# Adaptive block, 32 sequences of 64: turn loops written out, self-attention probabilities divided before their transposes, value bias folded into the output bias

**Trace summary.** The page is one execution under the profiler, slowest core; times in us unless marked ns, Lnnn a source line. Parts: engine busy times, 40 slices in busy tenths (PEclk is TensorE's granted clock), DMA queues, the critical chain, the costliest instruction groups (busy, mean ns, idle before and its releaser), DMA issues.

```text
span 967.4 us, 16802 instructions
## 1 busy us (share of the span) xinstructions
PE 910.1 (94%) x5242; PEld 561.3 (58%) x5242; DVE 556.9 (58%) x1372; ACT 393.3 (41%) x1424; POOL 306.7 (32%) x325
## 2 busy tenths in 40 slices
PE   6799999989999999999999999999984998999996
PEld 2344444557666666576476576665752445748862
DVE  5489761427648548468367386484543664606950
ACT  2678872544534534435345445444221014702100
POOL 6400037374454553663553555430103000000000
PEclk9899999979999999999999999999996999999999
DMA  6654434036246246256265363450855532024310
GB/s 205 193 179 166 150 119 125 23 117 220 57 144 216 56 153 209 79 171 198 82 201 152 118 215 87 152 197 17 284 201 202 193 138 88 2 89 152 112 82 22
DMA packets 48548, 134.64 MB, mean 139 GB/s; under 512 B 16011, under 2 KB 16107, under 8 KB 41058
## 3 DMA queue, kind: packets, MB, share of 16 engines
q1 hardware_dynamic: 30848, 97.62, 29.1%
q0 software_dynamic: 12576, 23.64, 8.5%
q10 hardware_dynamic: 5042, 12.33, 3.8%
HBM read 128.75 MB, written 21.55 MB: 155 GB/s over the span
## 4 chain that ended last, share of the span: by engine, by line
PE 73%; DVE 6%; issue 3%; ACT 2%; DMA 1%; POOL 1%; DVEq 0%; POOLq 0%; ACTq 0%
PE bank L687 6%; PE bank L715 6%; PE bank L758 6%; PE bank L917 6%; PE bank L982 6%; PE bank L696 6%; PE bank L743 6%; PE bank L660 4%; PE bank L649 4%; PE bank L671 4%; PE bank L623 3%; PE bank L706 3%; PE bank L968 3%; PE bank L1004 3%; PE bank L637 2%
## 5 line engine op out<-in xcount | busy, mean ns | idle before, releaser
L586 PE MATMUL bank<-arena 128*128 128x512 f32 x256 | 116.5, 609 | 13.7 <-DMA arena<-in_w_qkv 7.2
L1117 ACT ACTIVATE arena<-arena 128x320 f32<-128x320 f32 x128 | 71.0, 557 | 105.3 <-DVE arena L1466 104.9
L586 PEld LDWEIGHTS bank<-arena 128*128 128x128 f32 x256 | 48.8, 196 | 71.3 <-issue 63.7
L1734 POOL DMA_INDIRECT arena<-kv_new,arena x80 | 79.8, 998 | 30.2 <-issue 23.3
L1466 DVE CUSTOM_DVE_ANT_0 arena<-bank,arena 128x320 f32<-128x320 f32 x128 | 58.2, 490 | 44.8 <-PE bank L649 28.3
L1734 POOL DMA_INDIRECT arena<-in_cache,arena x64 | 66.0, 1030 | 29.5 <-issue 15.7
L1123 ACT COPY arena<-bank 128x384 f32<-128x384 f32 x128 | 59.9, 481 | 36.5 <-PE bank L671 36.3
L1840 POOL DMA_INDIRECT out<-arena x2 | 2.0, 1007 | 216.6 <-DVE arena L1725 216.6
L1791 POOL TENSOR_TENSOR arena<-arena 128x512 f32<-128x512 f32 x16 | 25.3, 1584 | 129.7 <-DVE arena L1531 129.7
L687 PE MATMUL bank<-arena 128*128 128x256 f32 x256 | 60.9, 396 | 3.9 <-issue 3.2
L1773 POOL TENSOR_SCALAR arena<-arena 128x320 f32<-128x320 f32 x32 | 45.0, 1408 | 59.9 <-DVE arena L1466 56.4
(11 more groups left out here) (191 smaller groups left out, 1684.9 us busy)
## 6 DMA issues: line engine op xcount, KB each, us to landing
arena<-in_w_exp SPq DMA_DIRECT2D x32, 1024.0 KB, 8.3
xh_rows<-arena SPq DMA_DIRECT2D x16, 512.0 KB, 2.7
arena<-in_f_qkv SPq DMA_DIRECT2D x8, 1024.0 KB, 9.1
arena<-in_w_main ACTq DMA_DIRECT2D x10, 512.0 KB
arena<-in_x_t ACTq DMA_DIRECT2D x16, 256.0 KB, 3.0
kv_new<-arena SPq DMA_DIRECT2D x16, 256.0 KB, 2.1
q_turned<-arena SPq DMA_DIRECT2D x16, 256.0 KB, 2.4
arena<-q_turned SPq DMA_DIRECT2D x16, 256.0 KB, 2.9
```

The source lines that it names most:

```text
L586: mm = pe.matmul(bank[2 * u + part][:], x_in[:, u, k, :], w_qkv[:, k, 512 * part:512 * part + 512], start=(k == 0), stop=(k == KD - 1))
L1117: nc.scalar.activation(cols, cols, ACT.Exp, bias=neg_c[:, s % 4:s % 4 + 1], scale=-1.0, accum_out=sum_c[:, s % 4:s % 4 + 1]).then_inc(expe ...
L1734: return pool.indirect_dma_start(out=dst, out_offset=None, in_=table, in_offset=bass.IndirectOffsetOnAxis(ap=idx, axis=0), bounds_check=to ...
```

**Starting point.**

| | before |
|---|---|
| profiled execution | 969.18 us, span 967.4 us, granted TensorE clock 0.978 of full |
| TensorE busy | 910.1 us (94%) |
| VectorE busy | 556.9 us (58%) |
| ScalarE busy | 393.3 us (41%) |
| GpSimd busy | 306.7 us (32%) |
| TensorE in 300-384, 384-468, 468-552, 552-636 us | 82.36, 83.72, 82.20, 83.86 of 84 us |
| TensorE share of the chain that ended last | 73% |
| output transposes (L737), 64 of them | 9.3 us busy |
| value product of self-attention (L730), 512 instructions | 17.8 us busy |
| value bias on VectorE (L1515), 32 | 22.0 us busy |
| scaling of the value product on VectorE (L1574), 16 | 10.4 us busy |
| last turn: probability transposes, value product, output projection begin | 704.38, 709.66, 714.54 us |

**Computes.**

```python
# x: (32, 64, 512) f32
def cond(x):                  # grouped attention, 8 query heads on 4 key heads, over a cache and a window of 256
    ...
def attn(x):                  # self-attention, 16 heads of 32, causal, 64 positions a sequence
    q = (x @ Wq.T + bq) ; k = (x @ Wk.T + bk) ; v = (x @ Wv.T + bv)      # split into 16 heads of 32
    scores = einsum('bhqd,bhkd->bhqk', q, k) / sqrt(32), causal mask
    probs = softmax(scores)
    attn = einsum('bhqk,bhkd->bhqd', probs, v)
    return attn @ Wo.T + bo
def cond2(x, id): return x @ W[id] + b[id]        # one of 16 experts for each sequence
x = x + attn(cond(x))
x = x + ffn(cond2(x, id))     # router picks 8 rows of each sequence; attention and a gated FFN on these
```

**Patch.** The hardware loops over the turns become Python loops, so every instruction of turns 0 to 5 exists once for each turn, and waits compare with constants. In self-attention VectorE multiplies the 128x1024 probabilities by the inverse sums behind each sum; TensorE's transposes wait for that. The value product has its operands exchanged (values stationary, transposed probabilities moving), so its result stands with head dimensions on partitions; ScalarE copies it straight into the tile that the output projection reads. The scaling of the product and its transposes go. The value bias is no longer added to each tile: ScalarE copies the values, and the prologue computes bv @ Wo once, with four matmuls, and VectorE adds it to the output bias.

```diff
@@ tensor
             def turn_self_probs(d, j):
-                pe.wait_ge(sa_exp.sem, sa_exp.at(d, j + 1))
+                pe.wait_ge(sa_norm.sem, sa_norm.at(d, j + 1))
                 for h in range(HP):
                     mm = pe.transpose(bank[2 * j + h // 4][:, (h % 4) * P:(h % 4 + 1) * P], pa[:, j, h], ident)
...
             def weigh_self_values(d, j):
...
-                for h in range(HP):
-                    for b in range(2):
-                        mm = pe.matmul(bank[j][64 * b:64 * b + 64, h * T:(h + 1) * T], pa_t[:, j, h, b * T:(b + 1) * T],
-                                       va[:, j, b, h * T:(h + 1) * T], start=True, stop=True)
+                for b in range(2):
+                    for h in range(HP):
+                        mm = pe.matmul(bank[j][64 * (h % 2):64 * (h % 2) + 64, h // 2 * P + b * T:h // 2 * P + (b + 1) * T],
+                                       va[:, j, b, h * T:(h + 1) * T], pa_t[:, j, h, b * T:(b + 1) * T], start=True, stop=True)
                 mm.then_inc(pva.sem, 1)
-
-            def turn_outputs(d, j):
-                pe.wait_ge(oa_norm.sem, oa_norm.at(d, j + 1))
-                for c in range(4):
-                    mm = pe.transpose(bank[2 + j][:, c * P:(c + 1) * P], oa[:, j, c * P:(c + 1) * P], ident)
-                mm.then_inc(oa_tr.sem, 1)
...
                     scores(d + 1, 6)
                     weigh_values(d + 1, 4)
-                turn_outputs(d, 0)
-                turn_outputs(d, 1)
                 if ahead >= 1:
                     turn_probs(d + 1, 5, 5)
                 project_outputs(d, u, 0)
...
             fold(2, (2, 3, 0, 1), (1,), (2, 3))
             pe.wait_ge(folded_dve, 2)
+            for k in range(KD):
+                mm = pe.matmul(bank[1][:], bv[:, k * P:(k + 1) * P], w_a_o[:, k, :], start=(k == 0), stop=(k == KD - 1))
+            mm.then_inc(folded, 1)
             fold(2, (2, 3, 0, 1), (2,), (0, 1))
...
-            with pe.Fori(0, (TURNS - 2) // 2) as i:
+            for i in range((TURNS - 2) // 2):
                 for u in range(2):
                     turn(i * 2 + u, u, 2)
@@ scalar
+            def copy_values(d, j):
+                act.wait_ge(va_done.sem, va_done.at(d, j + 1))
+                for r in range(2):
+                    rows_r = slice(64 * r, 64 * r + 64)
+                    ins = nc.scalar.copy(va[rows_r, j].rearrange("p b (h r d) -> p b h r d", r=2, d=AHD)[:, :, :, r, :],
+                                         bank[2 + j][rows_r, :].rearrange("p (b h d) -> p b h d", b=2, d=AHD))
+                ins.then_inc(va_cop.sem, 1)
...
                 nc.scalar.activation(pa[:, 1], pa[:, 1], ACT.Exp).then_inc(sa_exp.sem, 1)
+                copy_values(d, 0)
                 if ahead >= 1:
                     copy_keys(d + 1, 1, (0, 1), (2,))
+                copy_values(d, 1)
+                if ahead >= 1:
                     copy_probs(d + 1, 6)
...
                     exp_scores(d + 1, 10)
                     exp_scores(d + 1, 11)
+                for j in range(PT):
+                    act.wait_ge(pva.sem, pva.at(d, j + 1))
+                    nc.scalar.copy(oa_t[u][:, j].rearrange("p k n -> p (k n)"), bank[j][:]).then_inc(oa_cop.sem, 1)
+                if ahead >= 1:
                     copy_outputs(d + 1, 1 - u, 4)
-                for j in range(PT):
-                    act.wait_ge(oa_tr.sem, oa_tr.at(d, j + 1))
-                    nc.scalar.copy(oa_t[u][:, j].rearrange("p k n -> p (k n)"), bank[2 + j][:]).then_inc(oa_cop.sem, 1)
@@ vector
+            def divide_self(d, j):
+                dve.wait_ge(sa_rec.sem, sa_rec.at(d, j + 1))
+                rows = pa[:, j].rearrange("p h b t -> p (h b) t")
+                nc.vector.tensor_tensor(rows, rows, rec_a[:, j].unsqueeze(2).to_broadcast([P, 2 * HP, T]), ALU.mult).then_inc(sa_norm.sem, 1)
...
                 subtract_top(d, 1)
-                for j in range(PT):
-                    add_value_bias(d, j)
                 sum_self(d, 0)
+                divide_self(d, 0)
                 if ahead >= 1:
                     for s in (8, 9):
                         mask_scores(d + 1, s)
                 sum_self(d, 1)
+                divide_self(d, 1)
                 if ahead >= 1:
                     for s in (8, 9):
                         divide_probs(d + 1, s)
...
-                for j in range(PT):
-                    dve.wait_ge(sa_rec.sem, sa_rec.at(d, j + 1))
-                    dve.wait_ge(pva.sem, pva.at(d, j + 1))
-                    nc.vector.tensor_tensor(oa[:, j].rearrange("p (n d) -> p n d", d=AHD), bank[j][:].rearrange("p (n d) -> p n d", d=AHD),
-                                            rec_a[:, j].unsqueeze(2).to_broadcast([P, AH, AHD]), ALU.mult).then_inc(oa_norm.sem, 1)
...
+            dve.wait_ge(folded, 3)
+            nc.vector.tensor_tensor(bo, bank[1][:], bo, ALU.add).then_inc(folded_dve, 1)
@@ inputs
-        "bv": v["L0_attn_bv"].reshape(HP, 2, AHD).transpose(1, 0, 2).reshape(D), "bo": v["L0_attn_bo"], "router": v["L0_ffn_w_router"],
+        "bv": c(np.repeat(v["L0_attn_bv"].reshape(KD, P).T, P, axis=1)), "bo": v["L0_attn_bo"], "router": v["L0_ffn_w_router"],
```

More of the change, by code:

```diff
@@ L165, in block_kernel @@
             oa_t.append(ar.take(PT, KD, P))
-        at = ar.next
-        oa = ar.take(PT, D)
-        ar.next = at
         x_t = ar.take(PT, KD, P)
@@ L355, in block_kernel @@
         pva = sig("pva_done", PT)
-        oa_norm = sig("oa_normed", PT)
-        oa_tr = sig("oa_transposed", PT)
+        sa_norm = sig("sa_probs_divided", PT)
         oa_cop = sig("oa_copied", PT)
@@ L530, in turn @@
                     load_queries(d + 2, 0)
-            with sp.Fori(0, (TURNS - 2) // 2) as i:
+            for i in range((TURNS - 2) // 2):
                 for u in range(2):
@@ L574, in _ @@
             for g in (proj, q_tr, k_tr, scored, p_tr, pv_done, qa_done, ka_done, sa_done, va_done, pa_tr, pva,
-                      oa_tr, z_done, x_tr, c_done):
+                      z_done, x_tr, c_done):
                 pe.sem_inc(g.sem, g.prime)
@@ L854, in _ @@
             attend(0, 6)
+            pe.wait_ge(folded_dve, 3)
             fold(2, (2, 3, 0, 1), (3,), (0, 1))
@@ L859, in _ @@
             pe.wait_ge(folded_act, 3)
-            pe.wait_ge(folded_dve, 3)
+            pe.wait_ge(folded_dve, 4)
             turn_keys(1, 0, (2, 3), (0, 1, 2))
@@ L1009, in _ @@
         def _(act):
-            for g in (summed, v_copied, rooted, normed, q_copied, keys_cop, exped, p_cop, o_cop, qa_act, ka_act, sa_exp, pa_act, oa_cop, x_cop):
+            for g in (summed, v_copied, rooted, normed, q_copied, keys_cop, exped, p_cop, o_cop, qa_act, ka_act, sa_exp, va_cop, pa_act, oa_cop, x_cop):
                 act.sem_inc(g.sem, g.prime)
@@ L1065, in _ @@
             act.wait_ge(s_win_in, 48)
-            for dst, source in ((bq, "bq"), (bk, "bk")):
+            for dst, source in ((bq, "bq"), (bk, "bk"), (bv, "bv")):
                 act.dma_start(dst, a[source]).then_inc(s_weights, 16)
-            for dst, source in ((bv, "bv"), (bo, "bo"), (router, "router")):
+            for dst, source in ((bo, "bo"), (router, "router")):
                 act.dma_start(dst, a[source].partition_broadcast(P)).then_inc(s_weights, 16)
@@ L1096, in copy_folded @@
             def copy_folded(n, banks):
-                act.wait_ge(folded, n + 1)
+                act.wait_ge(folded, (1, 2, 4)[n])
                 for m in range(2):
@@ L1181, in turn @@
                     exp_scores(d + 1, 11)
+                for j in range(PT):
+                    act.wait_ge(pva.sem, pva.at(d, j + 1))
+                    nc.scalar.copy(oa_t[u][:, j].rearrange("p k n -> p (k n)"), bank[j][:]).then_inc(oa_cop.sem, 1)
+                if ahead >= 1:
                     copy_outputs(d + 1, 1 - u, 4)
-                for j in range(PT):
-                    act.wait_ge(oa_tr.sem, oa_tr.at(d, j + 1))
-                    nc.scalar.copy(oa_t[u][:, j].rearrange("p k n -> p (k n)"), bank[2 + j][:]).then_inc(oa_cop.sem, 1)
-                if ahead >= 1:
                     exp_scores(d + 1, 12)
@@ L1223, in _ @@
             copy_outputs(0, 0, PAIRS_T - 1)
-            with act.Fori(0, (TURNS - 2) // 2) as i:
+            for i in range((TURNS - 2) // 2):
                 for u in range(2):
@@ L1290, in _ @@
             for g in (inverted, tabled, turned_v, cosd, roped, masked, recd, weighed,
-                      qa_dve, ka_dve, pa_dve, sa_mask, sa_max, sa_sum, sa_rec, va_cop, oa_norm, resid, hid, rscore, sc_cop, sa_sub):
+                      qa_dve, ka_dve, pa_dve, sa_mask, sa_max, sa_sum, sa_rec, sa_norm, resid, hid, rscore, sc_cop, sa_sub):
                 dve.sem_inc(g.sem, g.prime)
@@ L1452, in copy_folded @@
             def copy_folded(n):
-                dve.wait_ge(folded, n + 1)
+                dve.wait_ge(folded, (1, 2, 4)[n])
                 for m in range(2):
@@ L1509, in add_residual @@
```

(12 more changed lines are left out.)

**Estimate beforehand.** The prediction took TensorE to bound the turns, busy 82.2 to 83.9 us of every 84. Its terms summed as 969.6 + 17 + 3.4 - 3.2 - 2.5 = 984.3; it predicted 984 us, range 974 to 989.

**After the run.** New time over old: 1.033, so slower.

The changed kernel takes 1000.8 us (median of 4, 1000.46 to 1001.84) against 969.2 us before: ratio 1.033, 95% interval 1.0314 to 1.0346, so 31.6 us slower. The forecast was 984 us with a range of 974 to 989. It had the direction and the place, and about half of the size.

The account below looks back on a forecast made before the run.

Parts of the forecast that it names:

- the new stop: Inside a turn, TensorE stands 3.0 us before the second tile's probability transposes, until VectorE has masked, summed and divided.
- What the stop costs: Seven turns with a next step, 2.45 us each after what comes back: +17 us.
- The output transposes' removal: In each turn 1.0 us of TensorE work leaves, but waiting for ScalarE's copy lets only some 0.35 us come back.
- Loop heads: At the heads of the hardware loops, TensorE gives back 3.2 us of issue time.
- The bias product: Folding the value bias adds four 128x512 products, eight instructions of about 0.43 us, on a full TensorE: +3.4 us.
- The last turn: Nothing hides the old steps there; normalisation, transposes and their waits go: about -2.5 us.
- ScalarE's added copies of the values: The value bias moving to ScalarE costs nothing on the path.
- The rival by which the kernel would have been faster: Masks and sum run early, second transposes aren't held, 1.0 us a turn returns: about 959 us; chance of faster 0.13.

**Why the prediction had the direction and missed the size.**

The main cause of the 31.6 us: VectorE's new division of the second tile's probabilities stands behind the masks of the next step's scores, so TensorE stands still for 2.93 us in the middle of a turn, and around the end of that stop its granted clock falls from 1.00 to 0.50, for about 6.8 us in five of the seven turns and about 3.4 us in the first two. Both parts were shown apart. With the sum and division put ahead of the masks, and nothing else touched, the kernel took 962.7 us. With the wait kept and filled by products that nobody reads, it took 984.1 us. So of the 38.1 us between the changed and the reordered kernel, 1000.8 - 984.1 = 16.7 us are the clock, and 984.1 - 962.7 = 21.4 us the wait. Filled by transposes in place of products it took 982.1 us, which gives 18.7 and 19.4; the kernel with products spread from 980.6 to 986.6 us, so the split is known to some 3 us.

Step by step:

- TensorE bounds the turns, and the new stop adds to the time: right. The forecast put the stop at 3.0 us from the lengths of masks, sum, reciprocal and division in the trace before; the trace after shows 2.93 in each of the seven turns, 20.5 us together; the other 3.0 of the 23.5 us of this wait lie in the last turn.
- What the stop costs: here the forecast failed. It counted the idle time alone, at 2.45 us a turn net, or 17 us over seven turns. A turn grew from 66.40 us to 71.67, by 5.27. The missing term is the work behind the stop at half clock: the eight transposes, and the scores, values and transposes after them, take 1.94, 1.44, 1.55 and 1.54 us, where they took 1.09, 0.81, 0.88 and 0.87. Filling the wait gave 2.9 to 3.0 us back in each of the five turns with 6.8 us of half clock. Added to 984, the term of 16.7 gives 1001, against 1000.8 measured. That it comes so near is luck: the forecast was also 3.0 us short on the loop heads, and missed by 1.2 on the wait, 1.1 on the last turn and some 0.3 on the output transposes in the other direction.
- The output transposes' removal returns only about 0.35 us of their 1.0 us a turn: borne out as far as it was measured. The next transposes wait 0.41 us for ScalarE's copy, which the transposes used to cover. The reordered kernel's seven turns (674.31 - 213.20 = 461.1 us) are 2.1 us shorter than those of the kernel with the loops written out alone (675.81 - 212.62 = 463.2), 0.3 us a turn. That difference holds the rest of the change too; the removal wasn't tried alone.
- Loop heads, forecast at -3.2 us, the idle time shown: too small. By writing out alone the kernel became 5.75 us shorter (970.05 to 964.3), and its seven turns 6.2 us (469.4 to 463.2). Two passes of two turns took 134.5 and 134.7 us before and 132.4 each written out, 4.3 us together, of which the 3.2 are the part that shows as idle time. Another 1.6 us is no loop head: the first products of the first turn, which run partly at half clock in both kernels, took 10.18 us before and 8.62 written out, because in the profiled execution before they began earlier and so had more of the half clock.
- The bias product, forecast at +3.4 us: right. It is on TensorE's chain for 3.44 us, and from the start of the last long fold to the first turn it is 68.6 us, 65.1 before.
- The last turn, forecast at -2.5 us: from its first products to the expert's it takes 42.97 us, 44.39 before, -1.4. The old steps went, with the 2.63 us that the value product waited for VectorE, but the transposes now wait 1.34 and 1.68 us for VectorE's sums and divisions, where they waited 0.46. The clock is no part of this difference: it was at half for about 3.4 us here in both kernels (means of 0.86 in 704 to 716 us before and 0.87 in 737 to 750 us after).
- ScalarE's added copies of the values cost nothing on the path: right. In the turn that begins at 427 us they lie in 458.83 to 461.51 us, under TensorE's products, and the reordered kernel keeps them in turns of 64.2 to 67.2 us.

The terms together: bias product +3.5, loops written out -6.2 (the 1.6 us of clock in the first turn included), output transposes and the rest of the change -2.1, wait +20.8, clock +16.7, last turn -1.4, and 0.7 by which the prologue of the two profiled executions differs: +32.0 us, against 999.2 - 967.4 = 31.8 us of span. Wait and clock are here the differences of the seven turns' length: 481.9 with the wait filled, 461.1 reordered, 498.6 changed. The filled kernel's first turn took 71.4 us, its next ones 68.7, as it began with more half clock than the other two (mean 0.68 in 213.45 to 222 us, 0.83 in the changed kernel); so by these traces about 1.3 us more of the 37.5 belong to the clock and less to the wait.

The rival by which the kernel would have been faster put its hope in masks and sum running early enough. In the changed kernel's order they can't: VectorE was idle for 1.85 us ahead of the masks, with the sum of the second tile ready to run (its exponentials had ended at 458.93 us). In the other order sum and division run early, and the kernel is 7.4 us faster than the one before. That rival's 8 us for output transposes counted eight turns at 1.0 us, of which the last had a term of its own already.

One thing is open. In the first two turns the half clock lasted about 3.4 us, in the others about 6.8, behind the same stop of 2.93 us. The windows of the first three turns show it (length, busy time of the engines, granted clock):

```profile
252.00:260.00 8.00, 6.20 (x73) 4.70 (x75) 4.70 (x13) 2.34 (x8) 1.04 (x4) 0.79 0.01 2
322.00:330.00 8.00, 5.84 (x62) 4.39 (x64) 4.97 (x13) 2.68 (x8) 1.37 (x4) 0.79 0.01 3
393.00:401.00 8.00, 6.51 (x40) 4.68 (x42) 4.42 (x12) 1.44 (x4) 0.75 (x4) 0.57 0.01 2
```

In the second of them the clock also fell later than in the others (eight transposes in 1.06 us, the values and transposes behind them at half speed), and that turn took 70.33 us. Why it falls at another place and for another length there was not tried.

**What to carry to other kernels.**

When an engine that bounds a stage gets a new wait, price it twice: by its idle time, and, for TensorE, by what runs behind it at half clock. Here 2.9 us of idle time cost 5.7 to 6.0 us a turn, and 4.1 to 4.6 in the first two turns, by the turns of the changed and the reordered kernel. When a step is moved onto a path between two engines, look at what stands ahead of it in the other engine's in-order queue, and whether that waits for something it doesn't need; moving two lines turned 3.3% slower into 0.8% faster. Work removed from a full engine may have covered another engine's latency: a turn got back 0.3 of 1.0 us.

**What the hardware showed that was not expected.**

- An idle time of 2.93 us, after TensorE had been busy at a granted clock of 1.00, went with a clock of 0.50 for some 6.8 us in five turns and some 3.4 us in two; with 0.24 or 0.66 us of it left idle the clock stayed at 1.00.
- Twenty transposes in the gap held the clock at 1.00, as twelve instructions of products did. The Trainium skill, TensorE: Matmul & The Clock Gate, section "PE-mode transpose", says that transposes don't count as busy in the same way; in this kernel's f32 transposes, with products around them, that wasn't seen, and the measurement decides. What a longer stretch of transposes alone would do wasn't tried.
- A hardware loop cost 2.1 to 2.2 us for each pass of two turns (134.5 and 134.7 us, 132.4 written out). Of this, 1.7 and 1.9 us lie around the loop head, where the profile shows 1.50 (0.73 and 0.77) and 1.66 us (0.89 and 0.77) as idle time.
